# Pairwise field products: earlier weights, and one stream of growing chunks over all tiles

## What was changed

- The order of the loads: the rest of tile 0 moves to ScalarE's queue behind the two weight loads, and the long load of tiles 1 to 3 is issued only after both weight loads have landed.
- The chunks no longer end at a tile's end. The 156 product instructions of all tiles are one list, cut into 23 chunks in place of 32: 39, 75, 105, 96, 114, 120, 153 pairs and then 142 to 160, with 120 in the last. Each slot is as large as its largest chunk, so about 160 pairs (before: 135, 129, 105, 126).
- The projected fields of tile 0 are copied without a wait for VectorE; those of later tiles wait for the last chunk that reads the old ones, as before by chunk counts.
- The counts that VectorE gave out ahead are gone, as is one no-op before each store. A reserved scratch area for DMA is set to 1024 bytes, which leaves room for the slots.

```diff
-CHUNK_FIRST = [0, 1, 3, 6, 10, 15, 21, 28]
+CHUNK_FIELDS = [1, 2, 3, 3, 4, 5, 9, 14, 4, 5, 6, 8, 15, 4, 5, 6, 8, 16, 4, 5, 6, 8, 15]
 SLOTS = 4
...
             sp.dma_start(x_sb[:, 0:early], x_rows[:, 0:early]).then_inc(x_first_early_landed, DMA_DONE)
-            sp.dma_start(x_sb[:, early:row], x_rows[:, early:row]).then_inc(x_first_late_landed, DMA_DONE)
+            for landed in w_landed:
+                sp.wait_ge(landed, DMA_DONE)
             sp.dma_start(x_sb[:, row:tiles * row], x_rows[:, row:tiles * row]).then_inc(x_rest_landed, DMA_DONE)
...
+            for c, pairs in enumerate(chunk_pairs):
+                slot = c % SLOTS
+                sp.wait_ge(chunk_ready, c + 1)
+                sp.dma_start(out_rows[:, chunk_start[c] * dim:chunk_start[c + 1] * dim],
+                             products[slot][:, 0:pairs * dim]).then_inc(slot_free[slot], DMA_DONE)
...
-                act.wait_ge(chunk_ready, t * len(chunks) + (group_last_chunk[g] + 1))
+                if t > 0:
+                    act.wait_ge(chunk_ready, group_last_chunk[(t - 1) * groups + g] + 1)
...
             for h, landed in enumerate(w_landed):
                 act.dma_start(w_twice[h * dim:(h + 1) * dim, :], w).then_inc(landed, DMA_DONE)
+            act.dma_start(x_sb[:, early:row], x_rows[:, early:row]).then_inc(x_first_late_landed, DMA_DONE)
...
             dve.wait_ge(x_first_early_landed, DMA_DONE)
             dve.wait_ge(x_first_late_landed, DMA_DONE)
-            for t in range(tiles):
-                multiply_tile(t)
+            for c, chunk in enumerate(chunks):
+                slot = c % SLOTS
+                if c >= SLOTS:
+                    dve.wait_ge(slot_free[slot], DMA_DONE * (c // SLOTS))
+                for t, i, start in chunk:
...
+                last.then_inc(chunk_ready, 1)
...
-    nc = bacc.Bacc("TRN2", target_bir_lowering=False, num_devices=1)
+    nc = bacc.Bacc("TRN2", target_bir_lowering=False, num_devices=1, dynamic_dma_scratch_size=1024)
```

More of the change, by code:

```diff
@@ L30, in pair_start @@
         return i * (fields - 1) - i * (i - 1) // 2
[L32 to L37, removed]
+    fields_in_order = [(t, i, t * pair_start(fields - 1) + pair_start(i)) for t in range(tiles) for i in range(fields - 1)]
+    assert sum(CHUNK_FIELDS) == len(fields_in_order)
+    chunk_firsts = [sum(CHUNK_FIELDS[:c]) for c in range(len(CHUNK_FIELDS))]
+    chunks = [fields_in_order[first:first + count] for first, count in zip(chunk_firsts, CHUNK_FIELDS)]
+    chunk_start = [chunk[0][2] for chunk in chunks] + [tiles * pair_start(fields - 1)]
+    chunk_pairs = [end - start for start, end in zip(chunk_start, chunk_start[1:])]
     slot_pairs = [max(chunk_pairs[s::SLOTS]) for s in range(SLOTS)]
+    group_last_chunk = [max(c for c, chunk in enumerate(chunks) for t, i, _ in chunk if t * groups + i // GROUP == n)
+                        for n in range(tiles * groups)]
     x_rows = x.rearrange("(p t) f d -> p (t f d)", t=tiles)
     out_rows = out.rearrange("(p t) c -> p (t c)", t=tiles)
-    out_row = out.shape[1]
     early = EARLY_GROUPS * GROUP * dim
@@ L83, in _ @@
             sp.dma_start(x_sb[:, 0:early], x_rows[:, 0:early]).then_inc(x_first_early_landed, DMA_DONE)
-            sp.dma_start(x_sb[:, early:row], x_rows[:, early:row]).then_inc(x_first_late_landed, DMA_DONE)
+            for landed in w_landed:
+                sp.wait_ge(landed, DMA_DONE)
             sp.dma_start(x_sb[:, row:tiles * row], x_rows[:, row:tiles * row]).then_inc(x_rest_landed, DMA_DONE)
[L87 to L93, removed]
-            for t in range(tiles):
-                store_tile(t)
+            for c, pairs in enumerate(chunk_pairs):
[3 more added lines that the diff above has]
+                             products[slot][:, 0:pairs * dim]).then_inc(slot_free[slot], DMA_DONE)
             for slot in range(SLOTS):
-                sp.wait_ge(slot_free[slot], DMA_DONE * (uses * tiles + 1))
+                sp.wait_ge(slot_free[slot], DMA_DONE * len(chunks[slot::SLOTS]))
         @block.gpsimd
@@ L180, in _ @@
         def _(dve):
[L181 to L199, removed]
             dve.wait_ge(x_first_early_landed, DMA_DONE)
             dve.wait_ge(x_first_late_landed, DMA_DONE)
-            for t in range(tiles):
-                multiply_tile(t)
+            for c, chunk in enumerate(chunks):
[3 more added lines that the diff above has]
+                for t, i, start in chunk:
+                    if i % GROUP == 0:
+                        dve.wait_ge(xw_ready, t * groups + (i // GROUP + 1))
+                    later = fields - 1 - i
+                    at = (start - chunk_start[c]) * dim
+                    x_at = t * row + (i + 1) * dim
+                    last = nc.vector.tensor_tensor(
+                        products[slot][:, at:at + later * dim].rearrange("p (j e) -> p j e", e=dim),
+                        xw_sb[:, i * dim:(i + 1) * dim].unsqueeze(1).to_broadcast([P, later, dim]),
+                        x_sb[:, x_at:x_at + later * dim].rearrange("p (j e) -> p j e", e=dim), ALU.mult)
+                last.then_inc(chunk_ready, 1)
 def kernel(r_inputs, L0_rec_w):
```

## The computation

```python
xw = jnp.einsum('bfd,de->bfe', inputs, w)      # inputs 512x40x64, w 64x64
p = xw[:, PAIR_I, :] * inputs[:, PAIR_J, :]    # 780 pairs, i < j
return p.reshape(B, -1)                        # 512 x 49920
```

## The kernel as it stood

| | before |
|---|---|
| median of three runs | 260.82 us |
| the profiled execution: its time, its span | 260.72 us, 258.6 us |
| VectorE busy | 219.3 us (85%) |
| TensorE busy | 65.6 us (25%) |
| ScalarE busy | 27.9 us (11%) |
| DMA, mean over the span | 416 GB/s, 107.58 MB |
| HBM read, written | 5.28 MB, 102.24 MB |
| chain that ended last | VectorE 67%, DMA 22% |

### Profiler output for the unedited kernel

One profiled execution on the slowest core, in us unless ns is written; L12 is line 12 of the kernel. 1 busy time (PEld: TensorE's weight loads), 2 busy tenths in 40 slices (PEclk: granted clock), 3 DMA queues, 4 the chain that ended last, 5 costly groups with the idle time before them and its releaser, 6 DMA issues.

```text
span 258.6 us, 1204 instructions
## 1 busy us (share of the span) xinstructions
PE 65.6 (25%) x400; PEld 49.6 (19%) x400; DVE 219.3 (85%) x156; ACT 27.9 (11%) x81; POOL 0.7 (0%) x6
## 2 busy tenths in 40 slices
PE   1599440254610051054800050154100000000000
PEld 1477330133510031033600030033100000000000
DVE  0299999999969999999859999999759999999200
ACT  3244010011300011011300011011200000000000
POOL 1000000000000000000000000000000000000000
DMA  7968899999999999999999999999999999999995
GB/s 283 457 274 380 356 413 404 428 420 485 399 418 427 452 426 419 480 422 409 424 432 436 439 418 461 425 425 429 416 431 439 433 459 417 435 433 450 394 447 246
DMA packets 5205, 107.58 MB, mean 416 GB/s; under 512 B 720, under 2 KB 720, under 8 KB 848
## 3 DMA queue, kind: packets, MB, share of 16 engines
q1 hardware_dynamic: 5040, 107.48, 96.8%
q10 hardware_dynamic: 160, 0.03, 0.1%
HBM read 5.28 MB, written 102.24 MB: 416 GB/s over the span
## 4 chain that ended last, share of the span: by engine, by line
DVE 67%; DMA 22%; issue 2%; PE 0%; DVEq 0%; ACTq 0%; ACT 0%; SPq 0%
DVE products L194 67%; DMA out_dram<-products 19%; DMA w_twice<-w_dram 3%; PE xw_ps L122 0%; DVEq L46 0%; ACTq L175 0%; ACT xw_sb L157 0%; SPq L91 0%; DVEq L191 0%
## 5 line engine op out<-in xcount | busy, mean ns | idle before, releaser
L194 DVE TENSOR_TENSOR products<-xw_sb,x_sb 128x2496 f32<-128x2496 f32 (+12 forms) x156 | 219.3, 1493 | 21.7 <-ACT xw_sb L157 11.3
L122 PE MATMUL xw_ps<-w_twice,xT_sb 64*128 64x64 f32 x320 | 43.4, 429 | 114.5 <-ACT xT_sb L151 109.2
L122 PEld LDWEIGHTS xw_ps<-w_twice,xT_sb 64*128 64x128 f32 x320 | 37.0, 321 | 126.7 <-ACT xT_sb L151 115.0
L157 ACT COPY xw_sb<-xw_ps 128x256 f32<-128x256 f32 x40 | 15.1, 377 | 150.6 <-DVE products L194 135.4
L113 PE MATMUL xT_ps<-ident,x_sb 128*128 128x128 f32 x80 | 25.4, 441 | 3.6 <-DMA x_sb<-x_dram 3.6
L151 ACT COPY xT_sb<-xT_ps 128x256 f32<-128x256 f32 x40 | 14.9, 381 | 3.7 <-PE xT_ps L113 3.5
L113 PEld LDWEIGHTS xT_ps<-ident,x_sb 128*128 128x128 f32 x80 | 12.6, 208 | 7.2 <-issue 3.6
L151 ACT ACT_TABLE_LOAD x1 | 1.3, 1283 | 1.9 <-issue 1.9
L104 POOL TENSOR_SCALAR_AFFINE_SELECT ident<-ident 128x128 f32<-128x128 f32 x1 | 0.3, 292 | 0.2 <-POOL ident L102 0.2
L102 POOL MEMSET ident<- 128x128 f32 x1 | 0.2, 204 | 0.3 <-POOLq L217 0.3
L217 POOL MEMSET const-bfloat16-1.0<- 128x1 bf16 x1 | 0.1, 101 | 0.0
## 6 DMA issues: line engine op xcount, KB each, us to landing
out_dram<-products SPq DMA_DIRECT2D x8, 3360.0 KB, 14.7
out_dram<-products SPq DMA_DIRECT2D x4, 4320.0 KB, 15.8
out_dram<-products SPq DMA_DIRECT2D x4, 4128.0 KB, 16.6
out_dram<-products SPq DMA_DIRECT2D x4, 4032.0 KB, 15.0
out_dram<-products SPq DMA_DIRECT2D x4, 2400.0 KB, 16.0
out_dram<-products SPq DMA_DIRECT2D x4, 2112.0 KB, 16.9
out_dram<-products SPq DMA_DIRECT2D x4, 1248.0 KB, 16.1
x_sb<-x_dram SPq DMA_DIRECT2D x1, 3840.0 KB, 13.7
```

Source lines behind the costliest of these rows:

```text
L122: last = nc.tensor.matmul(xw_ps[g % 2][:, side, pair * dim:(pair + 1) * dim], xT_sb[d_rows, g % 2, pair, :], w_twice[d_rows, :], start=Tru ...
L157: nc.scalar.copy(xw_sb[:, g * GROUP * dim:(g + 1) * GROUP * dim].rearrange("p (pair side e) -> p side pair e", side=PAIR, e=dim), xw_ps[g ...
L194: last = nc.vector.tensor_tensor(products[slot][:, at:at + later * dim].rearrange("p (j e) -> p j e", e=dim), xw_sb[:, i * dim:(i + 1) * d ...
```

## Timing with the edit

Change in run time: -1.2%.

The changed kernel takes 257.59 us (median of four runs, 257.14 to 257.84), against 260.7 us for the kernel before on the same chip: a ratio of 0.9876, with a 95% interval of 0.9862 to 0.9891, or 3.1 us less.

What follows compares the result with a forecast made beforehand. The prediction took store traffic at 432 GB/s as the limit over most of the span. Closing the 3.3 us gap, less about 1 us early, plus about 1 us from smaller gaps, nets about 3.3 us: 257.4 us, range 255.4 to 259.2.

Steps and rivals of the forecast that it cites:

- Stores, not VectorE, are the limit: From 126 to 190 us the DMA engines are fully busy at 432 GB/s; VectorE stands still for 5 of 64 us.
- The first product 4.5 us earlier: At the start: with the long load held back, weights take about 4 us, first product near 7 instead of 11.30 us.
- A gap of 3.3 us between 16 and 32 us closes: DMA, at 0.78 and 0.81 there, loses 3.3 us of all 16 engines; stores moving up 4.5 us should close this.
- The first 8 us lose about 1 us: At the start: the long load starts some 3 us later, so this stretch, at 0.84 before, loses about 1 us more.
- Smaller gaps before 44 us give another 1 us back: DMA gaps elsewhere before 44 us may give back another 1 us.
- Nothing for the larger slots and the stream: Larger slots let VectorE run further ahead, but DMA is already saturated there; they and the stream over tiles get no gain.
- The way to the other side: Larger stores spread the DMA engines apart or lower their rate by 2%, costing 4 to 5 us; slower: chance 0.06.

## Review

### Why the prediction was right

The predicted 257.4 us met 257.59 us, and the mechanism was the one named: over most of the span the stores set the pace, so time could come only from DMA time that was idle near the start. That the number came so close is in part luck, since some smaller terms were off and their errors nearly cancel.

**The cause.** The order of the loads lets the first product start at 7.55 us in place of 11.30, so the first stores are there before the DMA engines run dry: between 16 and 32 us these moved 411 and 434 GB/s in place of 330 and 344. With the order of the loads alone, in the old chunks, the kernel took 258.72 us against 261.37 us for the kernel before on a second chip: 2.65 us less, where the whole change brought 3.1 on the first. With the new chunks and slots alone it took 260.64 us on that second chip, 0.7 us less than before. The two parts together make 3.35 us, against 3.1 measured for the whole, which their intervals allow.

**Stores, not VectorE, are the limit: right.** Before and after, DMA moves 433 GB/s between 80 and 240 us, though VectorE's waits for slots went from 10.4 us to none. With the loads alone changed these waits rose to 12.2 us, and the kernel was still 2.65 us faster. The Trainium skill, "DMA: Bandwidth & Descriptors", section "Specifications", gives 435 GB/s as the fabric ceiling and about 358 GB/s as the limit of memory for one core; the trace agrees with the first, and its 433 GB/s of stores lies above the second.

**The first product 4.5 us earlier: right in kind, a little too large.** It came 3.75 us earlier. The step that was off is the landing of the inputs: the weights were there in time (2.8 us each), and the first projected group at 6.29 us, but VectorE also waits for the rest of tile 0, which took 5.50 us from 1.97 us on. The prediction expected the weights at about 4 us from the hold on the long load alone. With that hold but the 1 MB rest of tile 0 left on its old queue the second weight load took 6.0 us, the first product started at 9.02 us and the kernel gained 1.4 us; the move of that load behind the weights, which the prediction gave no term of its own, is as much a part of the cause. And without the hold, with that move alone, the kernel was 3.1 us slower than before.

**A gap of 3.3 us between 16 and 32 us closes: right.** DMA moved 1.37 MB more there, 3.2 us at 433 GB/s.

**The first 8 us lose about 1 us: right. Smaller gaps before 44 us give another 1 us back: only in part.** The loss was 0.55 MB, 1.3 us. From 8 to 16 us another 0.3 us was lost, and from 32 to 44 us, where DMA went from 411 to 430 GB/s, 0.5 us came back. Another 0.8 us came from 44 to 80 us, where the prediction had put nothing. With the long load held back but the 1 MB load left on its old queue, the first 8 us lost much more (168 GB/s in place of 325).

**Nothing for the larger slots and the stream: mis-sized.** They alone measured 0.7 us, with an interval of 0.2 to 1.0 us. Which of the fewer stores, the larger slots or the missing no-op brings it was not tried. One place to look is the end: with the old chunks and the new loads DMA still moved 42 GB/s between 254 and 256 us, with the whole change nothing, though both had moved the same amount by 240 us.

**The way to the other side did not come.** It was that larger stores would lower the rate of the DMA engines or spread them apart. They moved 433 GB/s in 23 stores as in 32, and in the executions profiled they were done no later than with the old chunks and the new loads, though the last store is larger.

### What to carry to other kernels

When one resource is saturated for most of the span, look for the stretch where it is not, and ask what would have kept it fed there; engine waits inside the saturated stretch are nearly free (here 10.4 us of them, and at most 1.0 us came of removing them together with the other changes to the chunks). Small loads that gate the first work should land before a long load enters the same DMA engines, and what is needed next can go behind them on their own queue, but then only with the long load held back: without that hold this kernel became 3.1 us slower than it was before. A hold has its own price, the idle DMA time until the long load starts, so what gates it must be quick: with weights that took 6.0 us DMA moved 168 GB/s in the first 8 us, with weights that took 2.8 us 256.

### What the runs showed of the hardware

- **A 16 KB load took up to four times as long beside large loads.** The second weight load took 2.8 us with the large loads behind it, 6.0 us beside the 1 MB load (rows of 8 KB), 8.2 us in the kernel before, beside all three input loads, and 11.3 us where the long load (rows of 30 KB) was issued ahead of it. Whether the size of the rows or of the load makes the difference was not tried. By the Trainium skill, "DMA: Bandwidth & Descriptors", section "Queues, rings and completion order", each DMA engine takes its queues in turn, a whole packet of one before the next; that fits the order of these durations, but no run here shows the turns themselves. The landings of the two weight loads (shortest, median, longest; us) in these four kernels, in that order:

```profile
DMA to landing us min/median/max: 2.8/2.8/2.8
DMA to landing us min/median/max: 3.9/4.9/6.0
DMA to landing us min/median/max: 3.0/5.6/8.2
DMA to landing us min/median/max: 3.9/7.6/11.3
```

- **Where a load stands in the queues can matter by more than its issue time.** With the 1 MB load beside the weights, on the other queue, the kernel took 1.4 us less than before; with it behind them, on their own queue, 3.1 us less (each against the kernel before on its chip). Queue and order changed together, so their shares are not known apart. The Trainium skill, "DMA: Bandwidth & Descriptors", section "Issuing engines are not separate DMA queues", says that issuing from several engines saves only the sequencer's time to start a DMA. The measured difference, 1.7 us, is more than that: the move started the 1 MB load 0.8 us later (1.97 in place of 1.16 us), and the second weight load landed after 2.8 us in place of 6.0. Stores go out on one queue in every kernel here, so no run shows what several would do to the rate.
- **Fewer, larger transfers left the rate as it was.** With the new loads in both, SyncE's queue, which carries the stores, had 4896 packets in the old chunks and 3600 in the new ones (packets, MB, share of 16 engines), and the saturated rate stayed at 433 GB/s.

```profile
q1 hardware_dynamic: 4896, 106.43, 96.7%
q1 hardware_dynamic: 3600, 106.43, 97.0%
```
